# Fused graph attention, 8 cores: two of the first four x chunks requested through ScalarE's DMA queue

## The diff under test

ACT's own DMA queue issues the transfers of x chunks 0 and 2 of the first group, as ACT's first work, ahead of its table load. SP issues Wk block 0, x chunks 1 and 3, and all later transfers in the order that they had. Destinations, sizes and semaphores are the same.

```diff
@@ block.sync @@
             load_weight(K, Wk, 0)
-            for c in range(KC):
-                load_x(0, c)
+            load_x(0, 1)
+            load_x(0, 3)
             load_weight(Q, Wq, 0)
             load_weight(K, Wk, 1)
             load_weight(Q, Wq, 1)
@@ block.scalar @@
+            for c in (0, 2):
+                act.dma_start(x_staged(0, c), xT[0, c]).then_inc(x_loaded[0][c], 16)
             w_high(K, 0)
             for c in range(KC):
                 xT_high(0, c)
```

## The program it belongs to

```python
def reference(x, mask, Wq, bq, Wk, bk, Wv, bv, Wo, bo):   # x: 128 x 128 x 512 float32, mask: 128 x 128 x 128
    q, k, v = heads(x @ Wq + bq), heads(x @ Wk + bk), heads(x @ Wv + bv)     # 16 heads of 32
    scores = jnp.einsum('bhqd,bhkd->bhqk', q, k) / math.sqrt(32)
    scores = jnp.where(mask[:, None] == 0, -jnp.inf, scores)
    attn = jax.nn.softmax(scores, axis=-1)
    out = jnp.einsum('bhqk,bhkd->bhqd', attn, v).transpose(0, 2, 1, 3).reshape(b, s, 512)
    return layernorm(x + (out @ Wo + bo))                 # over the last axis, eps 1e-5
```

## Where the time went without the edit

| what | value |
|---|---|
| time, median of 3 runs | 267.61 us (267.47 to 267.67) |
| time of the profiled execution | 268.38 us |
| its span on the slowest core (core 2) | 266.6 us |
| spans of all cores | 265.1 to 266.6 us |
| PE busy | 252.6 us (95%) |
| DVE busy | 208.6 us (78%) |
| ACT busy | 177.7 us (67%) |
| POOL busy | 62.3 us (23%) |
| PE's share of the chain that ended last | 87% |
| DMA's share of it | 2% |

### One profiled run, no edit

One profiled execution on the slowest core, in us unless ns is written; L12 is line 12 of the kernel. 1 busy time (PEld: TensorE's weight loads), 2 busy tenths in 40 slices (PEclk: granted clock), 3 DMA queues, 4 the chain that ended last, 5 costly groups with the idle time before them and its releaser, 6 DMA issues.

```text
span 266.6 us, 5773 instructions; the slowest of 8 cores (265.1 to 266.6 us)
## 1 busy us (share of the span) xinstructions
PE 252.6 (95%) x2084; PEld 206.2 (77%) x2084; DVE 208.6 (78%) x386; ACT 177.7 (67%) x649; POOL 62.3 (23%) x88
## 2 busy tenths in 40 slices
PE   7699999999999999999999999999999999888890
PEld 7588887888888878788887878788887878676770
DVE  1649899878859697987949598987939798978972
ACT  3558787898678492938769393837659293868833
POOL 1020000039630703022340613016000302300614
PEclk9799999999999999999999999999999999999998
DMA  6999000505030241303040110303000010300104
GB/s 130 294 312 305 26 4 30 129 0 130 24 108 0 74 95 45 88 0 91 0 130 0 43 50 25 106 0 120 0 4 0 32 50 2 119 0 4 39 2 157
DMA packets 11837, 18.48 MB, mean 69 GB/s; under 512 B 1440, under 2 KB 3488, under 8 KB 11808
## 3 DMA queue, kind: packets, MB, share of 16 engines
q1 hardware_dynamic: 11808, 18.10, 23.0%
HBM read 13.90 MB, written 4.19 MB: 68 GB/s over the span
## 4 chain that ended last, share of the span: by engine, by line
PE 87%; DVE 3%; POOL 3%; DMA 2%; issue 1%; ACT 1%; SPq 0%; POOLq 0%; ACTq 0%; DVEq 0%
PE kq_bank L692 32%; PE pT_bank L692 30%; PE pT_bank L768 11%; PE scores L753 7%; PE oy_bank L783 6%; DMA probsT<-xT 2%; POOL rows L327 1%; PE oy_bank L692 1%; POOL rstd L336 1%; ACT probs L405 1%; DVE probs L551 1%; PE scores L820 1%; DVE probs L529 0%; DVE neg_max L537 0%; POOL var_eps L333 0%
## 5 line engine op out<-in xcount | busy, mean ns | idle before, releaser
L405 ACT ACTIVATE probs<-probs,neg_max 128x128 f32<-128x128 f32 x256 | 99.0, 389 | 5.1 <-DVE neg_max L537 5.1
L529 DVE TENSOR_TENSOR probs<-scores,mask_add 128x512 f32<-128x512 f32 x64 | 41.1, 683 | 23.1 <-PE scores L753 16.3
L551 DVE TENSOR_TENSOR probs<-probs,inv_sum 128x512 f32<-128x512 f32 x64 | 47.0, 734 | 2.2
L405 ACT ACTIVATION_READ_ACCUMULATOR probs<-probs,neg_max 128x1 f32 x256 | 48.2, 188 | 0.0
L415 ACT ACTIVATE probsT<-pT_bank 128x512 f32<-128x512 f32 x64 | 34.7, 594 | 16.0 <-PE pT_bank L768 16.0
L398 ACT ACTIVATE k_all<-kq_bank,bias_cols 128x512 f32<-128x512 f32 x16 | 11.0, 686 | 49.7 <-PE kq_bank L692 49.7
L537 DVE TENSOR_REDUCE neg_max<-probs 128x4 f32<-128x512 f32 x64 | 40.6, 676 | 0.0
L768 PE MATMUL pT_bank<-ident,probs 128*128 128x128 f32 x256 | 34.4, 276 | 2.5 <-DVE rows L575 0.9
L768 PEld LDWEIGHTS pT_bank<-ident,probs 128*128 128x128 f32 x256 | 28.4, 140 | 7.6 <-DVE probs L551 2.5
L333 POOL TENSOR_TENSOR var_eps<-mean_var,eps 128x1 f32<-128x1 f32 x16 | 3.0, 190 | 133.3 <-DVE mean_var L594 133.3
L692 PE MATMUL kq_bank<-xT_hi,wk_hi 128*128 128x512 f32 x64 | 25.8, 404 | 2.2 <-DVE xT_lo L507 2.1
(11 more groups left out here) (103 smaller groups left out, 439.1 us busy)
## 6 DMA issues: line engine op xcount, KB each, us to landing
rows<-x SPq DMA_DIRECT2D x16, 256.0 KB, 3.7
result<-rows SPq DMA_DIRECT2D x16, 256.0 KB, 2.0
x_raw<-xT SPq DMA_DIRECT2D x8, 256.0 KB, 3.0
probsT<-xT SPq DMA_DIRECT2D x4, 256.0 KB, 6.6
adj_in<-adj SPq DMA_DIRECT2D x16, 64.0 KB, 6.2
probs<-Wv SPq DMA_DIRECT2D x4, 256.0 KB, 8.1
rows<-xT SPq DMA_DIRECT2D x4, 256.0 KB, 9.1
probs<-Wk SPq DMA_DIRECT2D x2, 256.0 KB, 5.5
```

The source lines that it names most:

```text
L405: last = nc.scalar.activation(probs[two][:, h, :], probs[two][:, h, :], ACT.Exp, bias=neg_max[:, two, h:h + 1], accum_out=exp_sum[:, two, ...
L529: nc.vector.tensor_tensor(probs[u % 2][:, heads(i), :], scores[:, :, i * S:(i + 1) * S], mask_add[:, g % 2, i, :].unsqueeze(1).broadcast_t ...
L551: nc.vector.tensor_tensor(probs[two][:, heads(i), :], probs[two][:, heads(i), :], inv_sum[:, two, heads(i)].unsqueeze(2).broadcast_to([P, ...
```

## On the chip

Run time went up by 0.74%.

| kernel | median | range |
|---|---|---|
| before | 267.54 us | 266.83 to 268.49 |
| changed | 269.60 us | 267.99 to 270.60 |

The change makes the kernel slower: ratio 1.0074, 95% interval 1.0050 to 1.0098. The profiled execution of the changed kernel took 269.67 us, with a span of 267.9 us on its slowest core, which is now core 5.

The account below looks back on a forecast made before the run. It took the arrival of the first transfers to bound the kernel where the change acts. About 0.4 us on ordinary cores and about 1 us on the late, time-setting one summed to 0.8 us less: 266.8 us, between 265.9 and 268.0.

Parts of the forecast that it names:

- the late core: Slowest core, K of unit 0 evicted at 13.79 us against 12.42 on core 0; forecast to gain about 1 us.
- the requests go out 0.4 to 0.9 us earlier, and this reaches the end of the span: First x transfers: chunks 0 and 1 requested 0.4 us earlier, 2 and 3 about 0.9; gains by 14 us reach the end.
- the table load moves behind two requests and costs nothing: ACT's start: two issues, about 0.9 us, delay its table to near 2.9 us, still a microsecond before Wk block 0.
- the hole before chunk 1 is what can be won: ACT's 2.96 us idle between x chunks 0 and 1: winnable, and with it the clock, averaging 0.79 there.
- late arrivals spread the cores by 1.4 us, and the late core sets the time: K eviction of unit 0: 13.79 us on the slowest core, 12.42 on core 0, spread put down to late arrivals.
- the way to the other side: First product: Wk block 0 and chunk 0 interleave with chunks 1 and 2, late start, clock down; 0.7 us more, 268.3; chance 0.16 for slower by over 0.2%.

## Looking back

### Why the prediction was wrong

The prediction was 266.8 us, 0.8 us faster, with a range of 265.9 to 268.0 us; the changed kernel took 269.60 us, 0.74% slower than the kernel before. Its sum gave about 1 us to the late core, which it took to set the time, and then took 0.8 us off, without a reason for the difference.

**The main cause.** On four of eight cores the first weight block landed at 5.31 to 6.25 us instead of 3.50 to 4.17 us. On the slowest of them PE idled 2.08 us between its warm-up matmuls and the first product, the clock hadn't risen yet, and PE ran the product at 1.2 instead of 2.4 GHz (matmuls 0.43 us apart instead of 0.23) until 14.25 us. On a second of the four the clock hadn't risen either (it did at 10.44 us); on the other two it had, and fell again at 7.80 us, within 3.01 us of idle PE, and at 10.04 us, behind 1.92 us of it. The four evicted K at 12.85 to 15.04 us. The loss is in the clock and not in the data. With the late transfers left as they are and nine more warm-up matmuls, the clock had risen by 7.68 us on all eight cores and stayed up, and the kernel took 267.47 us; the kernel before with the same nine took 267.40 us. So the whole difference of 2.1 us goes away when PE has work until its clock is up and the data are in, though the block still landed at 6.20 to 6.54 us on four cores. Chunk 3 of x, without which the product can't end, landed on those four cores at 9.09 to 9.59 us, within the 8.24 to 9.65 us of before, so the weight block alone had slack. The reverse holds as well, in a smaller size: seven warm-up matmuls fewer in the kernel before, with its weight block in by 3.7 us, cost 0.46%.

**Step: the requests go out 0.4 to 0.9 us earlier, and this reaches the end of the span.** Its first half is right on the cores where the weight block was in time: K was evicted at 10.96 to 12.13 us on cores 0, 2, 4 and 7 instead of 12.29 to 12.44 us on the ordinary cores before. That it reaches the end is only weakly shown. In the two profiled executions those four have spans of 264.0 to 264.9 us, against 265.1 to 265.3 us before; but in 28 further executions of the kernel before the fastest core took 264.0 to 264.7 us (median 264.5), and in the ten of the changed kernel 263.7 to 264.7 us (median 264.0). It is worth nothing for the time, since the slowest of eight cores sets it.

**Step: the table load moves behind two requests and costs nothing.** Right: it ends at 2.93 us, and ACT waits another 0.8 to 3.3 us for the weight block.

**Step: the hole before chunk 1 is what can be won.** Wrong. Every core has a hole in its transfers somewhere between 3.7 and 5.8 us, in both kernels. Throughput in 40 slices of the first 8 us, core 5 of the kernel before:

```profile
DMA  0000000038949998999990596990228995998888
GB/s 0 0 0 0 0 0 0 0 92 174 195 113 358 389 236 328 389 348 225 113 20 0 133 256 266 236 92 20 31 113 328 358 256 184 358 338 338 318 256 205
```

and of the changed kernel:

```profile
DMA  0000000001139986999300027995952699999996
GB/s 0 0 0 0 0 0 0 0 20 41 20 123 276 266 317 225 266 174 92 20 0 0 31 113 297 389 297 225 236 102 62 266 389 389 400 389 420 389 277 215
```

The change doesn't close it; it changes what is complete when it comes. Up to 4.0 us core 5 of the kernel before had moved 552 KB, in the order of its one queue: the weight block (256 KB) was in and chunk 0 all but in (they landed at 3.70 and 4.08 us), and only chunk 1 had to wait. Core 5 of the changed kernel had moved 200 KB of SP's queue and 144 KB of ACT's: 344 KB, of which neither transfer had its 256. In one line those 344 KB would have held the whole weight block. That sharing is what delays it was shown by three runs. With the block in two halves at the head of both queues it was whole by 4.37 us on all cores; with ACT's requests held back by 1.2 us it landed by 4.11 us on all cores; with chunk 2 alone on ACT's queue it was late again on four, at 5.31 to 6.49 us. The Trainium skill, "DMA: Bandwidth & Descriptors", section "Queues, rings and completion order", says that each DMA engine goes round the queues that have work, a packet from each in turn; the trace fits this, with 200 and 144 KB of the two queues moved side by side.

Sharing alone isn't the whole of it. On the four cores where the block was in time it shared in the same way and landed at 3.75 to 3.81 us, with chunk 0 at 4.00 to 4.06 us. Those cores had moved 652 to 658 KB over both queues by 4.0 us, the four late ones 344 to 400 KB, and the cores of the kernel before 446 to 568 KB. So in this execution, with both queues in use, half of the cores moved less by then than any core had with one, and on these the sharing left the block unfinished. The order decides even so: with the block in two halves at the head of both queues one core had moved only 284 KB by 4.0 us, and its block was whole at 3.95 us.

**Step: late arrivals spread the cores by 1.4 us, and the late core sets the time.** Wrong twice. The spread was not one of arrivals. In the kernel before, chunks 1 to 3 landed at 8.05, 8.83 and 9.38 us on core 2, the slowest, and at 7.80, 8.55 and 9.46 us on core 7, which evicted K 1.37 us earlier. What differs is the clock behind the gap before chunk 1. Core 2, PE:

```profile
9.58 0.76 PE L692 MATMUL kq_bank<-xT_hi,wk_hi 128*128 128x512 f32 x1 [2.12 <-DVE xT_lo L507]
10.14 0.63 PE L692 MATMUL kq_bank<-xT_lo,wk_hi 128*128 128x512 f32 x1
```

Core 7, PE:

```profile
9.33 0.47 PE L692 MATMUL kq_bank<-xT_hi,wk_hi 128*128 128x512 f32 x1 [2.19 <-DVE xT_lo L507]
9.64 0.39 PE L692 MATMUL kq_bank<-xT_lo,wk_hi 128*128 128x512 f32 x1
```

PE idled as long on both; on core 2 the clock fell at 9.07 us, on core 7 it stayed up. And this was an exception, not a term of the median: the profile came from a run of 268.38 us, while the median was 267.61 us, and in 28 further executions of the kernel before 25 had no core above 266.0 us. In the other three one core took 266.4 or 266.5 us, with a mean granted clock of 0.985, the lowest of its execution.

**The term that was left out of the sum.** The prediction named the way to the other side with the right mechanism, the interleaving of the weight block with the chunks and the lower clock, but its sum took this at nothing, sized it at 0.7 us as a rival, and gave being slower by over 0.2% a chance of 0.16. It measured 2.1 us. Its price could have been read from the profile before: the two cores that had the lower clock there evicted K 1.2 to 1.5 us later than the others, and starting such a product 2 us later leaves it less slack. It is also no rare case of one core: in the profile of the changed kernel the block was late on four of eight, three of them evicted K after 13.7 us, and the time is their maximum.

**Open.** Why the transfers pause somewhere between 3.7 and 5.8 us, and why only some of the cores had moved too little by then. In both profiles of these transfers, with 10 and with 19 warm-up matmuls, exactly one core of each neighbouring pair (0 and 1, 2 and 3, and so on) had the block after 5 us, and with chunk 2 alone on ACT's queue it was again one of each pair (0, 2, 4 and 7). Which resource decides it wasn't tried. It is open as well why equal gaps take the clock down on one core and not on another.

### What to carry to other kernels

A second DMA queue doesn't only bring requests forward: its packets stand beside those of the first, and the transfer that is needed first gives up part of its bandwidth to one that is needed later. Ahead of the first product of this kernel, order was worth more than early requests, so keep the critical transfer alone in front. Where PE is kept busy until its first data come, size that filling for the latest core, and for the core whose clock rises last, since a product at the lower clock can cost more than the late data. Before counting a slow core of one profile as a term, compare that execution's own time with the median, and look at what its engines waited for and at their clock before blaming the arrivals.

### What the runs showed of the hardware

- Splitting the first transfer evenly over both queues got it in by 4.37 us on all cores, but chunk 0, requested next on ACT's queue at 1.33 us, landed only at 7.84 to 9.04 us. With the single queue chunk 0 was requested at 1.15 us and landed by 5.05 us on every core. Sharing with chunk 1, which SP had requested at 1.35 us, chunk 0 lost some 4 us, far more than its own 256 KB would take at the 286 GB/s of the profile before (0.9 us).
- Requests themselves became slower on some cores: on core 5 of the changed kernel the next three issues of SP took 0.67 to 0.78 us each; before, and on core 0 after, 0.43 us.

Core 5 of the changed kernel, SP:

```profile
2.08 0.67 SPq L238 DMA_DIRECT2D probs<-Wq  x1
2.79 0.70 SPq L238 DMA_DIRECT2D probs<-Wk  x1
3.53 0.78 SPq L238 DMA_DIRECT2D probs<-Wq  x1
```

- The reading of the clock can miss a low stretch: core 5 of the changed kernel reads 1.00 from 6 to 14 us while its matmuls start 0.43 us apart. Its first record is the rise at 14.25 us.
- With PE busy from 1.5 us on, the clock rose at 4.36 to 7.68 us on the eight cores of the changed kernel with 19 identity matmuls, so ten of them, which end at 5.4 to 6.2 us, don't reach the rise on every core. The core where it rose last was core 1, at 7.68 us.
